# A two-layer decoder on one core: weights of the joint projection split during the first experts, places and weights kept on chip, first experts' products padded to 128 rows, a new last stage

## The chip, the core and the metric

The kernel runs on one core of one Trainium2 chip. Such a core has a matrix engine (TensorE, "PE" in the profile; its weight loads are listed apart as "PEld"), VectorE ("DVE"), ScalarE ("ACT"), GpSimd ("POOL") and SyncE ("SP"), which here only starts transfers. The engines run programs of their own and meet at semaphores; transfers between memory and the chip are carried by 16 DMA engines, which all engines' queues share. The metric is the device time of one execution in microseconds.

## The reference

A decoder of two layers works on T = 2048 tokens (8 sequences of 256) of 512 features in float32. Each layer has three blocks, and each block ends in a layer norm of the sum with its input. Of the six blocks the change touches the third, the fourth and the sixth:

```python
# third: 64 experts, 8 per token, at most 128 tokens each, hidden size 192
dest = jnp.where(pos < CAP, slot_expert * CAP + pos, E * CAP)      # a place per token and choice
hmid = silu(xb @ w_gate) * (xb @ w_up)                             # xb: [64, 128, 512]
yb = hmid @ w_down                                                 # 192 -> 512
out = out.at[slot_token].add(yb[dest] * topk_w)
# fourth: selective scan, per sequence of 256
xs, z = split(x @ W_in.T)                                          # 512 -> 2 x 1024, the joint projection
u = silu(causal_conv4(xs)); dt_r, B, C = split(u @ W_x.T)          # 128, 16, 16
dt = softplus(dt_r @ W_dt.T + b_dt); A = -exp(A_log)
h = exp(dt * A) * h + dt * B * u                                   # 1024 x 16 states, over time
y = ((h * C).sum(states) + u * D) * silu(z);  return y @ W_out.T
# sixth: 4 experts, 2 per token, 512 tokens each; their rows are weighted, added to x and normed
```

## The kernel before

The stages run one after another. Each is a function that opens a `Space` of buffers and semaphores; when it closes, the semaphores are cleared and all engines meet at a barrier, so no instruction of a stage starts ahead of it. Inside a stage each engine has its own program (`@block.sync`, `gpsimd`, `scalar`, `vector`, `tensor`), and the order on an engine is the order in which it is written. The letters in the profile's names are the stages: c1 the first routing (printed as `c_`, like the experts), c2 the first experts, d1 the joint projection, d2 the scan, f1 to f3 the second routing, experts and mixing.

**First routing** (`norm_route`, line 1124). Tokens are normed, eight experts are picked for each and places counted. SyncE stores the normed tokens, and per group the places and weights, into device memory.

**First experts** (`moe0_experts`, line 1401). A loop of eight rounds with U = 8 experts each, and eight buffers for the weights (`gu`, `wd`) and the gathered tokens (`xb`). Per expert TensorE turns the tokens round (line 1509, four transposes), makes the gate and up products (1517, four matmuls), turns the hidden product round (1524 and the line after it, two transposes, of 128 and of 64 features) and makes the output product (1531, 1532: one matmul over 128 rows of `hT`, one over 64). ScalarE copies the turned tokens (1466) and applies SiLU; VectorE multiplies gate by up, copies the turned hidden product in two pieces and copies the output (1495), which GpSimd stores to `slots_y`; GpSimd also gathers the tokens (1442). SyncE loads an expert's weights, 1 MB, as soon as the product that used the buffer is done. A round drains at its end: the loop on TensorE has U + 3 steps.

**Joint projection** (`mix_project`, line 1654). First the 16 chunks of `W_in` (each 128x512) are loaded by SyncE, copied by ScalarE into a rounded part `w_hi`, and the rest `w_lo` is made by VectorE. On VectorE these chunks alternate with the mixing of the first batch: GpSimd gathers the eight experts' rows of a half batch into `g` (line 1792, by the places loaded into `pl`), and VectorE adds each with its weight to `xm` (1886). Norm, transposes and the split of the tokens into `x_hi` and `x_lo` follow, and then the first product (1982: three matmuls for each of w_hi·x_hi, w_hi·x_lo, w_lo·x_hi). Eight batches of 256 tokens run through `project`, where batch b's products stand beside the mixing of batch b + 1 and the step sizes of batch b - 1. The step sizes need one buffer pair for all batches (`v_sb`, `r_sb`); `biased` (1822 and 1823) fills them from the matmul `step` and first waits until the stores of the batch before are done; `logs` takes Exp and Ln on ScalarE, and VectorE makes dt and dt·u, which SyncE stores (1729). After the last batch these steps run alone. ScalarE there also starts the loads of the first batch's B and C, spread over all partitions (`FirstBC`, 2 MB each on chip).

**Scan** (`ssm1_scan`, line 2026). It opens with loads: dt·u, dt and u of the first batch (line 2107 on), A, D, the output weights. ScalarE takes Exp of A, VectorE negates it and makes eight 128x128 matrices `skip_sb` of D. Then per batch 32 steps: GpSimd multiplies B by dt·u (2175), ScalarE takes the exponentials (2221), VectorE scans (2279, 2281) and multiplies by C in 20 steps (2284), GpSimd in the other 12 (2167), TensorE sums and projects (2337, 2331, 2312). Four buffers lie between GpSimd's product and the scan.

**Second routing** (`moe1_route`, line 2658). Its last result is the table `row_token`, copied from a matmul's output (2842). Places and weights go to device memory in two stores (2717, 2718) of single elements, and SyncE waits for them.

**Last stage** (`gather_mix_norm`, line 1535). A loop of four rounds over four buffers, 16 tiles of 128 tokens: SyncE loads tokens, places and weights of a tile, GpSimd gathers its two rows (1582), VectorE adds them (1619), takes mean and variance (1620, 1622), waits for ScalarE's square root (1592), takes the reciprocal (1624) and scales (1626); ScalarE stores (1595).

Of the kernel before, what the change touches and what calls it, by code (L numbers as in the profile page):

```python
# [8 lines left out]
F32 = mybir.dt.float32  # L9
# [1114 lines left out]
def norm_route(nc, v_sb, router, ident, before, ramp, tokens_of, x_tok, slot_token, places, weights):  # L1124
# [4 lines left out]
    with ExitStack() as phase:  # L1129
# [21 lines left out]
        wk = [m.sb(f"wk{i}", [P, G, K_]) for i in range(BUF)]  # L1151
        pl = [m.sb(f"pl{i}", [P, G, K_], U32) for i in range(BUF)]
# [5 lines left out]
        s_log, s_neg, s_exp, s_A, s_pos, s_pl = (m.sem(n) for n in "log neg exp A pos pl".split())  # L1158
        s_hot, s_pk, s_at, s_named, s_tab = (m.sem(n) for n in "hot pk at named tab".split())
        s_xo = [m.sem(f"xo{i}") for i in range(BUF)]  # L1160
        s_out = [m.sem(f"out{i}") for i in range(BUF)]
# [9 lines left out]
        def _(sp):  # L1171
# [4 lines left out]
            for g in range(GROUPS):  # L1176
# [3 lines left out]
                sp.wait_ge(s_pl, g + 1)  # L1180
                sp.dma_start(rows(places, g), pl[i][:, :, :]).then_inc(s_out[i], 16)
                sp.dma_start(rows(weights, g), wk[i][:, :, :]).then_inc(s_out[i], 16)
            for i in range(BUF):
                sp.wait_ge(s_xo[i], GROUPS // BUF * 16)
                sp.wait_ge(s_out[i], GROUPS // BUF * 32)
# [61 lines left out]
        def _(dve):  # L1247
# [24 lines left out]
            def route(g):  # L1272
                i = g % BUF
# [45 lines left out]
                if g >= BUF:  # L1319
                    dve.wait_ge(s_out[i], g // BUF * 32)  # L1320
                link(nc.vector.tensor_tensor(pl[i][:, :, :], pf[:, :, :], far[:, :, :], ALU.add))
                link(nc.vector.tensor_tensor(ok[:, :, :], ok[:, :, :], wide(wn[:, :], K_), ALU.mult))
                nc.vector.tensor_tensor(wk[i][:, :, :], top[:, :, :], ok[:, :, :], ALU.mult).then_inc(s_pl, 1)
# [77 lines left out]
def moe0_experts(nc, x_tok, slot_token, w_gu, w_down, ident, y_slots):  # L1401
# [3 lines left out]
    with ExitStack() as phase:  # L1405
# [7 lines left out]
        h_sb = [m.sb(f"h{i}", [P, FF]) for i in range(2)]  # L1413
# [6 lines left out]
        s_const = m.sem("const")  # L1420
        s_in = [m.sem(f"in{i}") for i in range(BUF)]
        s_rows = [m.sem(f"rows{i}") for i in range(BUF)]
        s_T, s_xT, s_G, s_g, s_h, s_H, s_hT, s_Y, s_y = (m.sem(n) for n in "T xT G g h H hT Y y".split())
# [4 lines left out]
        def _(sp):  # L1428
            sp.dma_start(ident_sb[:, :], ident).then_inc(s_const, 16)
            with sp.Fori(0, E_ // U) as r:  # L1430
                for j in range(U):
# [4 lines left out]
                    sp.dma_start(wd[q][0:F2, 1, :], w_down[bass.ds(e, 1), P:FF, :].rearrange("e p n -> (e p) n")).then_inc(s_in[q], 16)  # L1436

# [21 lines left out]
        def _(act):  # L1459
            with act.Fori(0, E_ // U) as r:  # L1460
                for s in range(U + 2):
# [5 lines left out]
                    if 1 <= s <= U:  # L1467
# [7 lines left out]
        def _(dve):  # L1475
            with dve.Fori(0, E_ // U) as r:
# [165 lines left out]
F1 = DI1 // P  # L1642


class FirstBC:


    def __init__(self, nc, phase):
# [1490 lines left out]
```

## Time and profile before

| | us |
|---|---|
| median of three runs (lowest, highest) | 4777.92 (4775.51, 4779.34) |
| profiled execution, its own time | 4790.36 |
| span of its trace | 4788.6 |
| first experts, in the span | 2150.1 to 2512 |
| joint projection | 2517.6 to 2906 |
| scan | 2907.8 to 3790 |
| second experts | 4295.4 to 4704 |
| last stage | 4712 to 4788.6 |

Over the span TensorE is busy 82%, VectorE 59%, ScalarE 35%, GpSimd 29%; the mean granted clock of TensorE is 0.914 of full speed. The trace is read as follows. A window row gives, for a stretch of the span, its length, the busy time of PE, PEld, DVE, ACT and POOL in order (with the number of instructions; an engine without any is left out), the granted clock, the DMA engines' busy share and GB/s. A timeline row gives the start in the span, the time that it took, the engine (with "q" the engine's queue that starts transfers), the line, the operation, out<-in, the shapes and how many equal records are taken together (a float32 matmul and its weight load are two records each, so x4 is two matmuls), and in brackets the idle time of the engine before it and what ended it ("issue" where the trace shows nothing that it waited for). A group of the page gives the busy time of all of its instructions, the mean of one in ns and the idle time before them with its main releaser.

### The profile page before, as it was taken

The numbers are of one execution on the slowest core, as the hardware profiler recorded it, in microseconds if no ns is written. First come the engines' busy times: TensorE is split into PE (matmuls) and PEld (weight loads), VectorE is DVE, ScalarE is ACT, GpSimd is POOL, SyncE is SP. The second block draws the span as 40 slices with busy tenths as digits, with TensorE's granted clock in tenths as the row PEclk, the third lists the DMA queues.
The fourth block names the chain that finished last, engine by engine and source line by source line (L and its number), as shares of the span: only waits on it lengthen the run. The fifth ranks groups of instructions, "written<-read, shape, count | busy, mean of one in ns | idle before, by whom it ended". The sixth has DMA issues, their size and how long they took to land. (4 is left out here: it accounts for less than half of the span.)

```text
span 4788.6 us, 61695 instructions
## 1 busy us (share of the span) xinstructions
PE 3915.2 (82%) x19902; PEld 3042.3 (64%) x19902; DVE 2804.6 (59%) x4963; ACT 1669.4 (35%) x3411; POOL 1386.2 (29%) x1202
## 2 busy tenths in 40 slices
PE   7886899989999597759995994787877689839992
PEld 7886777767777475554445873555556467627772
DVE  5554445454544476972227866999999654533335
ACT  4333322232222120042214764555555422203431
POOL 0000000000000005662225525999999500010002
PEclk9998999999999898969997997999999899959996
DMA  3323433443343452119977544222330211023324
GB/s 110 128 93 126 115 90 86 105 111 91 86 105 91 141 165 69 39 46 336 321 246 220 167 148 162 84 84 84 105 128 29 92 45 66 31 82 103 105 96 119
DMA packets 532330, 556.51 MB, mean 116 GB/s; under 512 B 157795, under 2 KB 431523, under 8 KB 526544
## 3 DMA queue, kind: packets, MB, share of 16 engines
q1 hardware_dynamic: 497728, 470.19, 32.2%
q0 software_dynamic: 29632, 75.97, 4.8%
q10 hardware_dynamic: 4816, 8.53, 0.5%
q8 instruction: 69, 1.13, 0.1%
q14 instruction: 85, 0.70, 0.0%
HBM read 440.09 MB, written 135.43 MB: 120 GB/s over the span
## 5 line engine op out<-in xcount | busy, mean ns | idle before, releaser
L2337 PE MATMUL d_py<-d_h,d_ident 128*128 128x256 f32 x2048 | 522.7, 412 | 177.7 <-POOL d_h L2167 155.4
L2175 POOL TENSOR_TENSOR d_dBu<-d_B,d_dtu 128x1024 f32<-128x1024 f32 x256 | 597.1, 2367 | 118.0 <-DMA d_dt<-dt 118.0
L2337 PEld LDWEIGHTS d_py<-d_h,d_ident 128*128 128x128 f32 x2048 | 412.9, 206 | 284.0 <-POOL d_h L2167 184.3
L723 PE MATMUL a_pB<-a_uhi,a_whi 128*128 128x512 f32 x1152 | 484.6, 421 | 44.2 <-DVE a_ulo L610 44.0
L723 PE MATMUL a_pB<-a_uhi,a_wlo 128*128 128x512 f32 x1152 | 455.8, 396 | 0.0
L723 PE MATMUL a_pB<-a_ulo,a_whi 128*128 128x512 f32 x1152 | 454.5, 395 | 0.0
L2221 ACT ACTIVATE d_ph<-d_dt,d_A 128x255 f32<-128x255 f32 x1024 | 425.8, 461 | 0.1
L2281 DVE TENSOR_TENSOR_SCAN d_ph<-d_ph,d_dBu 128x1024 f32<-128x1024 f32 x160 | 365.9, 2287 | 24.5 <-ACT d_ph L2221 12.1
L1058 POOL TENSOR_TENSOR b_kv<-b_c 128x128 f32 (+11 forms) x256 | 100.3, 431 | 774.1 <-DMA b_c<-ctx_turned 770.4
L530 POOL DMA_DIRECT2D a_uraw<-u_feat x48 | 25.8, 539 | 1023.9 <-DVE a_ulo L610 583.8
L723 PEld LDWEIGHTS a_pB<-a_uhi,a_whi 128*128 128x128 f32 x1152 | 218.8, 190 | 110.6 <-DVE a_wlo L614 36.6
L723 PEld LDWEIGHTS a_pB<-a_uhi,a_wlo 128*128 128x128 f32 x1152 | 218.8, 190 | 50.4
L723 PEld LDWEIGHTS a_pB<-a_ulo,a_whi 128*128 128x128 f32 x1152 | 219.6, 191 | 37.8
L2167 POOL TENSOR_TENSOR d_h<-d_h,d_C 128x1024 f32<-128x1024 f32 x96 | 226.3, 2357 | 41.6 <-DVE d_h L2279 41.6
L2279 DVE TENSOR_TENSOR_SCAN d_h<-d_ph,d_dBu 128x1024 f32<-128x1024 f32 x96 | 218.8, 2279 | 4.7 <-ACT d_ph L2221 4.5
L1114 PE MATMUL b_py<-b_kv,b_toe 128*128 128x288 f32 x640 | 165.2, 414 | 46.6 <-POOL b_toe L1065 46.6
L2284 DVE TENSOR_TENSOR d_h<-d_ph,d_C 128x1024 f32<-128x1024 f32 x160 | 195.8, 1224 | 6.6
L696 DVE SCALAR_TENSOR_TENSOR a_W<-a_pG,a_cB,a_M 128x256 f32<-128x256 f32 (+1 forms) x384 | 142.7, 413 | 85.7 <-PE a_pG L744 69.2
L1792 POOL DMA_INDIRECT d_g<-slots_y,d_pl x128 | 148.4, 1159 | 139.5 <-DVE d_xm L1886 89.8
L1517 PE MATMUL c_pG<-c_gu,c_xT 128*128 128x384 f32 x512 | 178.8, 493 | 1.7 <-ACT c_xT L1466 1.7
L1114 PEld LDWEIGHTS b_py<-b_kv,b_toe 128*128 128x128 f32 x640 | 120.4, 192 | 91.3 <-issue 60.3
L614 DVE TENSOR_TENSOR a_wlo<-a_wraw,a_whi 128x1536 fp32r<-128x1536 f32 x48 | 84.4, 1758 | 145.6 <-ACT a_whi L550 135.3
(481 smaller groups left out, 9384.9 us busy)
## 6 DMA issues: line engine op xcount, KB each, us to landing
c_gu<-w_gu SPq DMA_DIRECT2D x64, 768.0 KB, 6.6
a_wraw<-w_bc SPq DMA_DIRECT2D x48, 768.0 KB, 7.5
a_alall<-alpha SPq DMA_DIRECT2D x24, 1024.0 KB, 5.2
c_wd<-w_down SPq DMA_DIRECT2D x64, 256.0 KB, 7.5
slots_y<-c_y POOLq DMA_DIRECT2D x64, 256.0 KB, 7.1
f_w1r<-w SPq DMA_DIRECT2D x64, 256.0 KB, 2.8
f_w2r<-w SPq DMA_DIRECT2D x64, 256.0 KB, 2.9
d_B<-bc SPq DMA_DIRECT2D x7, 2048.0 KB, 14.2
```

The lines of the kernel that those rows point to most:

```text
L696: ins = nc.vector.scalar_tensor_tensor(W[i % 4][:, lo:hi], pG[i % 4][:, lo:hi], cB[at][:, h, 2 * b + a:2 * b + a + 1], M[i % 2][:, lo:hi], ...
L723: ins = nc.tensor.matmul(out, a[:, k, cols], b[:, k, ts], start=(k == 0 and n == 0), stop=(k == F - 1 and n == 2))
L1114: ins = nc.tensor.matmul(py[i][:, o, 0:N], toe[i][:, (o - k) * P:(o - k + 1) * P], kv[i][:, k, :, :].rearrange("p b n -> p (b n)"), start= ...
L1517: ins = nc.tensor.matmul(pG[j % 2][:, 0:2 * FF], xT[j % 2][:, k * P:(k + 1) * P], gu[j % BUF][:, k, :], start=(k == 0), stop=(k == KD - 1))
L1792: pool.indirect_dma_start(g[k][:, :], None, y_slots, bass.IndirectOffsetOnAxis(ap=pl[i][:, c, k:k + 1], axis=0), bounds_check=SLOTS - 1, o ...
L2167: pool.tensor_tensor(h_sb[c % RH][:, :, :], h_sb[c % RH][:, :, :], C_sb[i][:, q * G:(q + 1) * G, :], ALU.mult).then_inc(s_hp, 1)
L2175: pool.tensor_tensor(dBu[c % RB][:, :, :], B_sb[i][:, q * G:(q + 1) * G, :], dtu_sb[i][:, f, :].unsqueeze(1).to_broadcast([P, G, L]), ALU. ...
L2221: ins = nc.scalar.activation(ph[c % 2][:, n, 1:L], dt_sb[i][:, f, 1:L], ACT.Exp, scale=A_sb[:, f, q * G + n:q * G + n + 1])
L2279: nc.vector.tensor_tensor_scan(flat(h), flat(decay), flat(term), 0.0, ALU.mult, ALU.add).then_inc(s_scan, 1)
L2281: nc.vector.tensor_tensor_scan(flat(decay), flat(decay), flat(term), 0.0, ALU.mult, ALU.add).then_inc(s_scan, 1)
L2284: nc.vector.tensor_tensor(h, decay, C_sb[i][:, q * G:(q + 1) * G, :], ALU.mult).then_inc(s_hv, 1)
L2337: ins = nc.tensor.matmul(py[f % 2][:, 0:L], ident_sb[:, :], h_sb[c % RH][:, n, :], start=False, stop=(q == Q - 1 and n == G - 1))
```

## The change

Places and weights of both routings are written into buffers that stay on chip until they are used; their stores and loads go. The eight rounds of the first experts each load one eighth of `W_in` (512 KB), which ScalarE copies into `w_hi` and VectorE subtracts into `w_lo` at the round's end; `w_in1` is laid out anew for this. The hidden product is padded with zeros from 192 to 256 features, so that all transposes and matmuls of the output product have 128 rows. In the projection the splitting is gone, gathers are written out on GpSimd, the last batch takes its step sizes into buffers of other names, in halves behind Ln, with the rectifier on VectorE; B and C of the first batch are loaded from the last batch but one on; what the scan needs first is loaded or made at the projection's end, into the memory of `w_hi` and `w_lo`. The last stage is written anew.

```diff
 # moe0_experts
+        w_raw = m.sb("wraw", [P, 2 * KD * DI1 // (E_ // U)])
 # sync, at the end of each round
+                sp.wait_ge(s_wl, r + 1)
+                sp.dma_start(w_raw[:, :], w_in[bass.ds(r, 1), :, :].rearrange("a p n -> (a p) n")).then_inc(s_raw, 16)
 # scalar, at the end of each round
+                act.wait_ge(s_raw, r * 16 + 16)
+                nc.scalar.copy(piece(w_hi, r), w_raw[:, :]).then_inc(s_wh, 1)
 # vector
+            for i in range(2):
+                nc.vector.memset(h_sb[i][:, FF:2 * P], 0.0).then_inc(s_set, 1)
+            for q in range(BUF):
+                nc.vector.memset(wd[q][F2:P, 1, :], 0.0).then_inc(s_set, 1)
-                        nc.vector.tensor_copy(hT[j % 2][:, 0, :], pH[j % 2][:, 0:P]).then_inc(s_hT, 1)
-                        nc.vector.tensor_copy(hT[j % 2][0:F2, 1, :], pH[j % 2][0:F2, P:2 * P]).then_inc(s_hT, 1)
+                        nc.vector.tensor_copy(hT[j % 2][:, :, :].rearrange("p c t -> p (c t)"), pH[j % 2][:, 0:2 * P]).then_inc(s_hT, 1)
 # vector, at the end of each round
+                dve.wait_ge(s_wh, r + 1)
+                nc.vector.tensor_tensor(piece(w_lo, r), w_raw[:, :], piece(w_hi, r).bitcast(F32), ALU.subtract).then_inc(s_wl, 1)
 # tensor
-                        nc.tensor.transpose(pH[j % 2][0:F2, P:2 * P], h_sb[j % 2][:, P:FF], ident_sb[:, :]).then_inc(s_H, 1)
+                        nc.tensor.transpose(pH[j % 2][:, P:2 * P], h_sb[j % 2][:, P:2 * P], ident_sb[:, :]).then_inc(s_H, 1)
-                        nc.tensor.matmul(pY[j % 2][:, :], hT[j % 2][0:F2, 1, :], wd[j % BUF][0:F2, 1, :], start=False, stop=True).then_inc(s_Y, 1)
+                        nc.tensor.matmul(pY[j % 2][:, :], hT[j % 2][:, 1, :], wd[j % BUF][:, 1, :], start=False, stop=True).then_inc(s_Y, 1)
 # mix_project, sync
-                for dst, src in ((pl, places), (xm, x_in), (wk, weights)):
-            for n, (k, cols) in enumerate(CHUNKS):
-                sp.dma_start(w_raw[n], w_in[k * P:(k + 1) * P, cols]).then_inc(s_w[n], 16)
+            sp.wait_ge(s_pz, NB * F1)
+            sp.dma_start(carried.A[:, :, :], a_log.rearrange("(k p) n -> p k n", p=P), allow_slow_non_contiguous=True).then_inc(carried.raw, 16)
+            sp.dma_start(carried.D[:, :], skip.rearrange("(k p) -> p k", p=P), allow_slow_non_contiguous=True).then_inc(carried.raw, 16)
             step_sizes(LAST - 1)
+            sp.wait_ge(s_out_dtu, 16)
+            sp.dma_start(carried.dtu[:, :, :], dtu_feat[:, :, 0:L].rearrange("k p t -> p k t")).then_inc(carried.streams, 16)
...
 # gpsimd
+                        if b == 0 and c == 0:
+                            pool.wait_ge(s_set, k + 1)
...
 # scalar
-            for n in range(len(CHUNKS)):
-                chunk(n)
+                if isinstance(b, int) and b == LAST - 1:
+                    act.wait_ge(s_out, 16)
...
-            for f in range(F1):
-                biased(LAST, f)
-            logs(LAST)
+            act.wait_ge(s_out_z[1 - LAST % 2], NB // 2 * 16)
+            for f in range(F1):
+                act.wait_ge(s_pd, LAST * F1 + f + 1)
+                nc.scalar.activation(v_last[:, f, :], pd[f % 2][:, 0:L], ACT.Abs, bias=bdt_sb[:, f:f + 1], scale=1.0).then_inc(s_v, 1)
...
+            for h in HALVES:
+                nc.scalar.activation(v_last[:, h, :], v_last[:, h, :], ACT.Ln, bias=one_sb[:, :], scale=1.0).then_inc(s_r, 1)
 # vector
+                nc.vector.tensor_copy(wk[i][:, :, :], weights[:, bass.ds(2 * b, 2), :]).then_inc(s_wk, 1)
-            step_sizes(LAST, 1)
+                nc.vector.tensor_scalar(r_last[:, f, :], pd[f % 2][:, 0:L], bdt_sb[:, f:f + 1], 0.0, ALU.add, ALU.max).then_inc(s_rl, 1)
...
+            for n, h in enumerate(HALVES):
+                dve.wait_ge(s_r, LAST + n + 1)
+                nc.vector.tensor_tensor(r_last[:, h, :], v_last[:, h, :], r_last[:, h, :], ALU.add).then_inc(s_dt, 1)
...
 # ssm1_scan
-            streams(0, 0)
+            sp.dma_start(ident_sb[:, :], ident).then_inc(s_const, 16)
-            act.wait_ge(s_const, 16 * CONSTS)
+            act.wait_ge(carried.ready, F1 + 1)
-            for f in range(F1):
-                nc.vector.tensor_scalar(skip_sb[:, f, :], ident_sb[:, :], D_sb[:, f:f + 1], None, ALU.mult).then_inc(s_skip, 1)
 # moe1_route
-            sp.wait_ge(s_pl, 2)
-            sp.dma_start(places.rearrange("(c p) k -> p c k", p=P), pl[:, :, :], allow_slow_non_contiguous=True).then_inc(s_out, 16)
-            sp.dma_start(weights.rearrange("(c p) k -> p c k", p=P), wk[:, :, :], allow_slow_non_contiguous=True).then_inc(s_out, 16)
-            sp.wait_ge(s_out, 32)
+def mix_out(nc, y_rows, x_tok, pl, wk, out):           # in place of gather_mix_norm
+    BUF, PER = 6, 4
...
+            def scaled(t):                             # scalar, after the root of tile t + 1
+                act.wait_ge(s_shift, t + 1)
+                nc.scalar.activation(o_sb[:, t, :], x_sb[:, t, :], ACT.Identity, bias=shift[:, t:t + 1], scale=sd[:, t:t + 1]).then_inc(s_ln, 1)
+            for t in range(TILES):                     # vector
+                mixed(t)
+                moments(t)
+                if t:
+                    shifted(t - 1)
+            shifted(TILES - 1)
```

## Rows read from the trace of the kernel before

**Rows 1.** Busy time by window, TensorE clock, DMA share, GB/s; two stretches of the first experts.

```profile
2152.00:2222.00 70.00, 58.01 (x193) 30.13 (x194) 13.23 (x39) 14.40 (x26) 20.12 (x24) 0.88 1.02 352
...
2308.00:2351.00 43.00, 42.76 (x145) 21.52 (x145) 11.39 (x32) 9.79 (x18) 12.95 (x16) 1.00 0.95 310
```

**Rows 2.** Timeline of TensorE in one expert: start us, us, instruction [idle before].

```profile
2397.13 1.02 PE L1531 MATMUL c_pY<-c_wd,c_hT 128*128 128x512 f32 x2
...
2398.08 0.29 PEld L1532 LDWEIGHTS c_pY<-c_wd,c_hT 64*128 64x128 f32 x2 [0.76 <-issue]
...
2399.14 0.66 PE L1509 MATMUL c_pT<-c_ident,c_xb 128*128 128x128 f32 x4
```

**Rows 3.** Timeline of TensorE in the scan.

```profile
3016.24 1.88 PE L2312 MATMUL d_po<-d_wo,d_yz 128*128 128x512 f32 x4
...
3017.95 0.59 PE L2331 MATMUL d_py<-d_u,d_skip 128*128 128x256 f32 x2
```

**Rows 4.** Timeline of VectorE and TensorE, end of a round of experts.

```profile
2256.94 0.69 DVE L1495 COPY c_y<-c_pY 128x512 f32<-128x512 f32 x1 [3.31 <-DMA slots_y<-c_y]
...
2259.37 0.27 PE L1524 MATMUL c_pH<-c_ident,c_h 128*128 128x128 f32 x1
```

**Rows 5.** Page, costliest groups: busy us, mean ns | idle before, releaser.

```profile
L2175 POOL TENSOR_TENSOR d_dBu<-d_B,d_dtu 128x1024 f32<-128x1024 f32 x256 | 597.1, 2367 | 118.0 <-DMA d_dt<-dt 118.0
...
L2284 DVE TENSOR_TENSOR d_h<-d_ph,d_C 128x1024 f32<-128x1024 f32 x160 | 195.8, 1224 | 6.6
```

**Rows 6.** Timeline, opening of the joint projection.

```profile
2518.04 4.27 DVE L1878 MEMSET d_g<- 128x512 f32 x8 [0.17 <-issue]
...
2524.83 1.03 POOL L1792 DMA_INDIRECT d_g<-slots_y,d_pl  x1 [0.30 <-issue]
...
2530.89 0.75 DVE L1886 SCALAR_TENSOR_TENSOR d_xm<-d_g,d_wk,d_xm 128x512 f32<-128x512 f32 x1 [3.10 <-DMA d_g<-slots_y,d_pl]
...
2557.00 0.74 DVE L1886 SCALAR_TENSOR_TENSOR d_xm<-d_g,d_wk,d_xm 128x512 f32<-128x512 f32 x1
...
2563.39 0.55 PE L1982 MATMUL d_px<-d_xhi,d_whi 128*128 128x256 f32 x1 [1.45 <-issue]
```

**Rows 7.** Timeline, end of the projection and start of the scan.

```profile
2868.43 0.41 DVE L1924 COPY d_dr<-d_prb 128x256 f32<-128x256 f32 x1
...
2881.86 0.47 ACT L1823 ACTIVATE d_v<-d_pd,d_bdt 128x256 f32<-128x256 f32 x1 [18.01 <-DMA dtu<-d_v]
...
2889.91 1.28 ACT L1829 ACT_TABLE_LOAD   x1
...
2901.17 0.37 SPq L1729 DMA_DIRECT2D dtu<-d_v  x1
...
2907.81 0.39 SPq L2107 DMA_DIRECT2D d_dtu<-dtu  x1
...
2926.01 2.27 DVE L2279 TENSOR_TENSOR_SCAN d_h<-d_ph,d_dBu 128x1024 f32<-128x1024 f32 x1
```

**Rows 8.** Timeline, end of the second routing.

```profile
4281.10 0.95 SPq L2718 DMA_DIRECT2D weights<-f_wk  x1
...
4289.86 0.17 DVE L2842 CAST f_row_token<-f_pR 128x16 uint32<-128x16 f32 x1 [9.22 <-PE f_pR L2874]
...
4295.35 0.35 SPq L2910 DMA_DIRECT2D f_ident<-ident  x1
```

**Rows 9.** Timeline, last stage.

```profile
4713.50 0.91 DVE L1609 MEMSET f_g<- 128x1024 f32 x1 [0.16 <-issue]
...
4781.61 1.53 DVE L1619 SCALAR_TENSOR_TENSOR f_x<-f_g,f_wk,f_x 128x512 f32<-128x512 f32 x2
...
4784.02 0.18 DVE L1622 BATCH_NORM_AGGREGATE f_mv<-f_st 128x2 f32<-128x6 f32 x1 [0.15 <-DVE f_st L1620]
...
4784.56 0.16 DVE L1624 RECIPROCAL f_sd<-f_sd 128x1 f32<-128x1 f32 x1 [0.36 <-ACT f_sd L1592]
...
4785.55 0.34 ACTq L1595 DMA_DIRECT2D out<-f_o  x1
```

More of the change, by code:

```diff
@@ L1 @@
+import math
 from contextlib import ExitStack
@@ L1121, with norm_route @@
 FAR = 1 << 20
-def norm_route(nc, v_sb, router, ident, before, ramp, tokens_of, x_tok, slot_token, places, weights):
+def norm_route(nc, v_sb, router, ident, before, ramp, tokens_of, x_tok, slot_token, pl, wk):
     LN_EPS = 1e-5
@@ L1641, with __init__, cut @@
+                        nc.tensor.matmul(pY[j % 2][:, :], hT[j % 2][:, 1, :], wd[j % BUF][:, 1, :], start=False, stop=True).then_inc(s_Y, 1)
 DI1, N1 = 1024, 16
 F1 = DI1 // P
-class FirstBC:
-    def __init__(self, nc, phase):
+class Carried:
+    def __init__(self, nc, phase, place, end):
         m = Space(nc, "d0", phase)
         self.B, self.C = m.sb("B0", [P, N1, L]), m.sb("C0", [P, N1, L])
-        self.loaded = m.sem("ldB0")
-def mix_project(nc, first_bc, y_slots, x_in, places, weights, ident, w_in, conv_w, conv_b, w_x, w_dt, b_dt, x_tok, u_feat, z_feat, dt_feat, dtu_feat, bc_feat):
+        at = [place]
+        def cut(name, *shape):
+            start, at[0] = at[0], at[0] + 4 * math.prod(shape)
+            return nc.alloc_sbuf_tensor_at("d0_" + name, [P, *shape], F32, offset=start)
+        self.dtu, self.dt, self.u, self.z = (cut(n, F1, L) for n in ("dtu", "dt", "u", "z"))
+        self.wo, self.skip, self.A, self.D = cut("wo", F1, D), cut("skip", F1, P), cut("A", F1, N1), cut("D", F1)
+        assert at[0] <= end
+        self.loaded, self.streams, self.u_in = m.sem("ldB0"), m.sem("ldstreams0"), m.sem("ldu0")
+        self.raw, self.exped, self.ready = m.sem("ldA"), m.sem("expA"), m.sem("ready")
@@ L1657, in mix_project @@
+def mix_project(nc, carried, y_slots, x_in, places, weights, ident, w_hi, w_lo, conv_w, conv_b, w_x, w_dt, b_dt, a_log, skip, x_tok, u_feat, z_feat, dt_feat, dtu_feat, bc_feat):
     LAST = NB - 1
@@ L2156, in spread_ready, with streams_ready @@
         def spread_ready(eng, k, i):
-            eng.wait_ge(first_bc.loaded, 32)
+            eng.wait_ge(carried.loaded, 32)
             if i or not first(k):
                 eng.wait_ge(s_B[i], (k + i) * 32)
+        def streams_ready(eng, k, i):
+            eng.wait_ge(carried.streams, 32)
+            if i or not first(k):
+                eng.wait_ge(s_dt[i], (k + i) * 32)
         @block.gpsimd
@@ L2655, with moe1_route @@
 FAR = 1 << 20
[L2658 removed]
+def moe1_route(nc, x_feat, w_router, b_router, before, ramp, tokens_of, ident, digits, digits_int, row_token, pl, wk):
     ROUNDS, TRIALS = 10, 7
```

390 lines of the change are left out of this document (178 added, 212 removed).

## The prediction

> **What bounds the kernel now.** The program runs its stages one after another on one core, with a barrier between two stages, so no single engine bounds it: each stage has its own limit, and each boundary a stretch in which one small chain runs alone. I read the busy table and the 40 slices of the page first (to find the stages), then the busy time of every engine by round inside the first experts, then the timeline at each boundary that the diff touches.
>
> In the experts TensorE is the limit. A round of eight experts has 42.76 busy of 43.00 us in 145 matmul records at clock 1.00, while DMA is busy 0.95 and moves 310 GB/s; one row stands for six rounds of the same 43.00 us [rows 1]. DMA is a close second: while the eight buffers fill it is at 1.02 and 352 GB/s [rows 1]. Inside one expert the reader should see the 64-row step. Its weight load starts together with its matmul at 2398.08, after 0.76 us of idleness, 0.95 after the 128-row one began, and the next transposes start 1.06 later: 2.01 us for the two output products [rows 2]. Two 128-row products of the same width elsewhere take 3017.95 - 3016.24 = 1.71 us, load included [rows 3].
>
> Around the experts the boundaries are latency chains. The projection's first matmul waits until 2563.39 for sixteen gathers that share VectorE with the splitting of weights [rows 6]. Behind its last batch ScalarE waits 18.01 us for a store to free a buffer, and the scan that follows starts at 2926.01, 18.2 us after its stage began at 2907.81 [rows 7]. The second routing ends in a slow store [rows 8]. The last stage is one serial loop per tile [rows 9].
>
> **The change, part by part.** Differences are taken in the profiled execution (span 4788.6, time 4790.36) and subtracted from the median, 4777.92; the 12 us between them are the same for both kernels, I assume.
>
> *Padding to 128 rows.* It takes the exposed load away: 2.01 - 1.71 = 0.30 us an expert [rows 2, 3], 2.4 a round, 64 x 0.30 = 19.2 us in all. The longer second transpose, the eight memsets of weights and two of products and the one wide copy in place of two cost nothing: the memsets run while TensorE waits for the first loads, the copy is on VectorE, which is mostly idle here.
>
> A rule speaks against this. The Trainium skill (TensorE: Matmul & The Clock Gate, "The mechanism" in Part 3) says that a weight load overlaps matmuls in flight only where the row groups differ. By it, 64 rows and 128 rows overlap in part, as do 128 and 128, so padding would free nothing. The pair of full-row products is against it: 1.71 us leave no room for a load in the open [rows 3].
>
> *Splitting W_in inside the experts.* Each round gains one load of 512 KB, one ScalarE copy and one VectorE subtraction of 128x1024. DMA: a round moves 43.00 us x 310 GB/s = 13.3 MB [rows 1], then 13.9; in 40.6 us that is 341 GB/s, against 352 seen at saturation [rows 1]. So the limit passes from TensorE to nearly a tie. VectorE: the subtraction (1.22, the nearest row of that shape and type [rows 5]) stands behind the last output copy of the round, which ends late because it waits for a store (2256.94 + 0.69), and ahead of the first product of the next round, whose transpose starts at 2259.37 [rows 4]. 1.74 us of slack are there now; the faster TensorE takes 0.6 of it (two experts), the subtraction 1.2 and its waits and those of the product behind it some 0.4: a stall of 0.5, or up to 1.4 where the store ends later still; I take 0.8 in seven rounds, 5.6 us. The ScalarE copy falls where ScalarE idles. SyncE now waits, ahead of the next round's loads, for the subtraction; behind that wait stands the load that needs the first product of the next round anyway, later by some microseconds. Sum for the experts: -19.2 + 5.6, and +3 for the tie in DMA: **-11**, bounds -18 (no tie, half the stall) and 0 (DMA holds 43.0 us a round).
>
> *The projection's opening.* Sixteen weight chunks (load, copy, subtraction) go; the gathers start after the first of eight memsets (2518.04 + 4.27 / 8) instead of after all eight and a load of the places, at 2524.83 - 1.33 = 2523.5 [rows 6]. GpSimd issues one every 1.03 + 0.30 = 1.33 us [rows 6]: the sixteenth starts at 2518.6 + 15 x 1.33 = 2538.5. A gather takes between 3 and 7.4 us to be used (the longest is the first one of now, behind the weight loads: 2523.5 to 2530.89 [rows 6]); with 4 MB less in the queues I take 4.7: last mix at 2543.2. From the last mix (2557.00) to the first product (2563.39) are 6.4 us, unchanged: 2549.6, against 2563.39: **-13.5**, bounds -15 and -11.
>
> *The projection's loop.* Adds one tiny copy (0.16 for one of 128x1 [rows 9]) and a wait on VectorE per batch, some 0.35 us, and removes two small loads. VectorE does not fill a batch; the two broadcast loads of B and C move ahead of the last two batches and share DMA with the gathers: +0.5, bounds 0 and +4.
>
> *The projection's end.* The step matmuls wait for the copy that begins at 2868.43 in both kernels. Then today: the wait to 2881.86 (13 us for the store of the batch before), 8.05 us for eight tiles with two ScalarE passes each (to 2889.91), 11.26 us to the last store's issue (2901.17), 6.64 to the next stage (2907.81) [rows 7]. New: other buffers, so the first pass starts at about 2869.6; one pass on ScalarE and one on VectorE, between 0.5 and 1.0 us a tile, I take 0.65: 5.2 us; the logarithms and products in halves 10.5 (four products of 1.22 [rows 5] begin after the first half): the issue is at 2885.3, 15.9 earlier. The first batch's streams (3 MB), read back at 2869 to 2882, are ahead of these stores; B and C (4 MB) are gone from the same place, so I add 0.5 only. The next stage starts at 2892.4.
>
> *The scan's start.* GpSimd waited for the streams (118.0 us of idleness ended by them [rows 5]) and ScalarE for constants. Both are on chip now: the first scan needs one GpSimd product (2.37 [rows 5]) and about 1.2 more: 3.5 after the start, 14.7 less than 18.2. Together -30.1. But VectorE used to find three products of GpSimd ready when it started, and loses that lead: GpSimd, with 256 such products of 2.37 and half-sums beside them, is nearly as full as VectorE, so the lead may not come back: +2.5 (0 to 7, three products at the most [rows 5]). The skip multiplies move to GpSimd and sit beside VectorE's passes: +1. **-26.6**, bounds -30 and -19.
>
> *Second routing.* The store issued at 4281.10 ends the stage; the next begins at 4295.35, though the last result was there at 4290.03 [rows 8]. At most these 5.3 us are to be had; a barrier of some 1.2 (0 to 2.3) remains: **-4.1**, bounds -5.3 and -3. The first routing's stores end before its table does: 0.
>
> *Last stage.* Six memsets of 0.91 + 0.16 from 4713.50 - 1.07 [rows 9] end at 4718.9, with the first gathers landed; then each tile costs VectorE 2.59 (4781.61 to 4784.02 + 0.18 [rows 9]) and 0.45 for two tiny operations of the tile before (0.16 each [rows 9] and the gaps between): 16 x 3.04 = 48.6. GpSimd needs 32 x 1.33 = 42.6 from 4713.5 and stays ahead. The last reciprocal, the scaling now on ScalarE and the issue take 1.9, and store and end 3.05 as now (4785.55 to 4788.6 [rows 9]): 4772.5 against 4788.6, -16; with 4 MB of tokens loaded at once beside the first gathers **-15.5**, bounds -17 and -11.
>
> Sum: -11 - 13.5 + 0.5 - 26.6 - 4.1 - 15.5 = -70.2: **4707.7 us**.
>
> **The rivals.** *DMA takes over in the experts.* Transfers need 341 GB/s and have 310 to 352 [rows 1]; GpSimd's output stores wait in the same engines. At some 325 GB/s a round takes 42.8 and the stage gains 1, not 11: 4718. For it: 0.95 busy already. Against: 352 over 70 us.
>
> *Padding frees nothing.* By the mechanism that no load is ever hidden behind a matmul of overlapping rows, TensorE keeps 43.0 us a round and pays for VectorE's piece: +5.6 instead of -11: 4724. That is the rule of the page named above; rows 3 speak against it.
>
> *The early reads hold up the last stores.* B, C and the first streams, 7 MB, go into the queues ahead of the last stores; if some 3 MB are still there when these are issued, they cost 3 MB / 352 GB/s [rows 1] = 8 us: 4716. Against: most of it has 12 us or more to drain.
>
> *Slower: the weight piece comes late.* ScalarE waits for each piece at the end of a round, in front of the next round's copies. It is issued after the last subtraction, some 31 us before that point. Were its landing over 31 us, TensorE would stand still in each of eight rounds; from 40 us on the kernel is slower than before, and at 50 us it is 8 x 19 - 70 = +82: 4860. Against: the longest transfer of that stage that I saw takes under 10.
>
> **How the numbers follow.** Forecast 0.66 (4707.7); DMA takes over 0.15; padding frees nothing 0.10; early reads 0.06; slower 0.03. The bounds of the parts do not fall together: the sum of the good ends is -85 (4693), of the bad ends -40 (4738). Range: 4690 to 4738, which takes in the two likeliest rivals, and the runs' own 4 us. About 0.2% (10 us) is what a measurement of this kernel tells from no change. Faster by more 0.95, within 0.02, slower 0.03.
>
> **What would show it.** In the profile after: the 64-row step gone and two 512-wide products in 1.71 us; a round of 40.6 to 42.5 us with DMA near 1.0, and a stall of TensorE at each round's first transpose of products; first projection product some 32 us after its stage starts, instead of 46; no ScalarE wait of 18 us behind the last batch; first scan 3.5 us after its stage; last stage 60 us instead of 76. Wrong would be: rounds still of 43 us; the gathers of the opening landing later than 5 us; GpSimd bounding the scan from its start.

## The result, and the profile after

The changed kernel takes 4706.47 us (median of four runs, 4698.86 to 4707.91) against 4777.47 us: ratio 0.9848, 95% interval 0.9831 to 0.9865, 71 us less. Forecast were 4707.7 us. The total fits; its terms do not, and that is what the rest is about. The runs before_again, unpad, heavy, bc_late and bc_mid below are one execution each: they are read by their stages, not by their whole time.

The trace records when the semaphores are cleared between two stages (below: the clearing). Cut there, the stages of two traces of each kernel (the second ones are from the runs before_again and after_again below) are, in us:

| stage | before | before again | after | after again | mean difference | forecast |
|---|---|---|---|---|---|---|
| all ahead of the first experts | 2149.3 | 2145.0 | 2141.9 | 2140.7 | -5.9 | 0 |
| first experts | 367.5 | 367.3 | 345.1 | 345.5 | -22.1 | -11 |
| joint projection | 390.3 | 390.3 | 369.2 | 370.2 | -20.5 | -28.4 |
| scan | 887.4 | 888.4 | 873.8 | 872.3 | -14.9 | -11.2 |
| linear attention | 403.8 | 403.1 | 406.5 | 406.4 | +3.0 | 0 |
| second routing | 96.1 | 95.6 | 91.7 | 91.9 | -4.0 | -4.1 |
| second experts | 416.3 | 416.3 | 416.8 | 414.3 | -0.8 | 0 |
| last stage | 76.9 | 77.8 | 56.9 | 57.3 | -20.3 | -15.5 |

(The forecast's -26.6 is split: -15.4 in the projection's end, -11.2 in the scan.) The stages from the first experts on add up to -79.6, the forecast to -70.2.

The busy time by window (window; length, busy us of PE, PEld, DVE, ACT and POOL, clock, DMA share, GB/s) shows a round of experts, now 40.15 to 40.3 us long (one of them 40.9), to set beside the second of [rows 1]:

```profile
2295.00:2335.00 40.00, 39.76 (x145) 22.84 (x144) 11.92 (x25) 10.74 (x19) 12.99 (x16) 1.00 1.03 369
2335.00:2376.00 41.00, 40.76 (x147) 23.21 (x147) 12.51 (x27) 10.74 (x19) 12.98 (x16) 1.00 1.03 363
```

TensorE is as full as before and does the same 145 matmul records in 3 us less; DMA is now at 1.03. The timeline of the two output products, beside [rows 2], and of a round's end, beside [rows 4]:

```profile
2249.00 1.02 PE L1541 MATMUL c_pY<-c_wd,c_hT 128*128 128x512 f32 x2
2249.43 0.19 PEld L1542 LDWEIGHTS c_pY<-c_wd,c_hT 128*128 128x128 f32 x1 [0.24 <-issue]
...
2250.72 0.60 PE L1519 MATMUL c_pT<-c_ident,c_xb 128*128 128x128 f32 x4
...
2242.52 0.60 PE L1519 MATMUL c_pT<-c_ident,c_xb 128*128 128x128 f32 x4
...
2243.01 0.69 DVE L1502 COPY c_y<-c_pY 128x512 f32<-128x512 f32 x1 [3.63 <-DMA slots_y<-c_y]
...
2243.62 1.22 DVE L1504 TENSOR_TENSOR w_lo<-c_wraw,w_hi 128x1024 f32 x1
...
2244.75 0.35 DVE L1490 TENSOR_TENSOR c_h<-c_g,c_pG 128x192 f32<-128x192 f32 x1
...
2245.54 0.27 PE L1534 MATMUL c_pH<-c_ident,c_h 128*128 128x128 f32 x1
```

The load of the second product now starts 0.43 us after the first matmul, under it, and the two products take 2250.72 - 2249.00 = 1.72 us. At the round's end the subtraction stands where the forecast put it, and its successor ends at 2245.10, just before TensorE wants it: the first transpose of a product comes 3.02 us after the round's first transposes, as in the kernel before (2256.35 to 2259.37). No stall in this round. Over the seven rounds' ends the trace shows TensorE waiting once for the product behind the subtraction (waits of TensorE from 2170 to 2480; engine, tile and line <- releaser: us in all, times, longest):

```profile
PE c_pH L1534 <- DVE c_h L1490: 0.6, 1, 0.6
```

The timeline of the projection's opening, end and the scan's start, beside [rows 6, 7]:

```profile
2487.74 4.27 DVE L1797 MEMSET d_g<- 128x512 f32 x8 [5.27 <-PEq L40]
...
2489.03 1.06 POOL L1707 DMA_INDIRECT d_g<-slots_y,c_places  x1 [6.86 <-DVE d_g L1797]
...
2514.07 0.75 DVE L1814 SCALAR_TENSOR_TENSOR d_xm<-d_g,d_wk,d_xm 128x512 f32<-128x512 f32 x1 [0.59 <-DMA d_g<-slots_y,c_places]
...
2515.96 1.28 ACT L1722 ACT_TABLE_LOAD   x1 [39.65 <-DVE d_mv L1821]
...
2521.97 0.58 PE L1916 MATMUL d_px<-d_xhi,w_hi 128*128 128x256 f32 x1 [1.40 <-DVE d_xlo L1834]
...
2829.73 0.42 DVE L1848 COPY d_dr<-d_prb 128x256 f32<-128x256 f32 x1
...
2831.28 0.47 ACT L1785 ACTIVATE d_z<-d_pd,d_bdt 128x256 f32<-128x256 f32 x1 [6.13 <-PE d_pd L1961]
...
2833.75 1.05 ACT L1785 ACTIVATE d_z<-d_pd,d_bdt 128x256 f32<-128x256 f32 x2 [1.20 <-PE d_pd L1961]
...
2838.52 1.28 ACT L1788 ACT_TABLE_LOAD   x1
...
2849.20 0.38 SPq L1690 DMA_DIRECT2D dtu<-d_z  x1
...
2856.88 0.36 SPq L2059 DMA_DIRECT2D d_ident<-ident  x1
...
2859.59 2.29 DVE L2207 TENSOR_TENSOR_SCAN d_h<-d_ph,d_dBu 128x1024 f32<-128x1024 f32 x1 [2.54 <-POOL d_dBu L2113]
```

From the stage's beginning to the first product are now 34.9 us instead of 46.6. But from the last mix to it are 7.90 us instead of 6.39, and a load of ScalarE's table for the square root is new on that way. ScalarE no longer waits 18 us for a store, but between pairs of tiles of 128 features it waits for TensorE. The first scan starts 2.7 us after its stage's first transfer instead of 18.2.

The second routing (beside [rows 8]) and the last stage (beside [rows 9]):

```profile
4228.25 0.17 DVE L2767 CAST f_row_token<-f_pR 128x16 uint32<-128x16 f32 x1 [9.21 <-PE f_pR L2799]
4229.53 0.34 SPq L2835 DMA_DIRECT2D f_ident<-ident  x1
...
4655.82 0.75 DVE L3024 SCALAR_TENSOR_TENSOR f_x<-f_g,f_weights,f_x 128x512 f32<-128x512 f32 x1 [3.20 <-DMA f_g<-rows_y,f_places]
...
4693.75 0.75 DVE L3025 SCALAR_TENSOR_TENSOR f_x<-f_g,f_weights,f_x 128x512 f32<-128x512 f32 x1
...
4696.39 0.75 DVE L3025 SCALAR_TENSOR_TENSOR f_x<-f_g,f_weights,f_x 128x512 f32<-128x512 f32 x1
```

Behind the routing's last result only the barrier is left, 1.1 us to the next stage's first transfer. A tile of the last stage costs VectorE 4696.39 - 4693.75 = 2.64 us; ahead of the first it waits 3.20 us for gathers.

### The profile page after: what moved, and what is told of

Its sections match the earlier page's. It is cut to its first block and busy times, and to the rows that moved or that the text cites. A ratio compares the mean times of both kernels' runs of the same rounds, so it can differ in the third digit from the quotient of the medians.

```text
span 4703.3 us, 60923 instructions
## 1 busy us (share of the span) xinstructions
PE 3908.7 (83%) x19902; PEld 3067.3 (65%) x19902; DVE 2800.1 (60%) x4912; ACT 1673.7 (36%) x3409; POOL 1396.9 (30%) x1211
## 5 line engine op out<-in xcount | busy, mean ns | idle before, releaser
L2209 DVE TENSOR_TENSOR_SCAN d_ph<-d_ph,d_dBu 128x1024 f32<-128x1024 f32 x160 | 366.0, 2287 | 25.2 <-POOL d_dBu L2113 12.4
L1707 POOL DMA_INDIRECT d_g<-slots_y,c_places x128 | 150.4, 1175 | 126.0 <-DVE d_xm L1814 80.9
```

Source lines behind the costliest of these rows:

```text
L1707: pool.indirect_dma_start(g[k][:, :], None, y_slots, bass.IndirectOffsetOnAxis(ap=places[:, 2 * b + c, k:k + 1], axis=0), bounds_check=SLO ...
L2209: nc.vector.tensor_tensor_scan(flat(decay), flat(decay), flat(term), 0.0, ALU.mult, ALU.add).then_inc(s_scan, 1)
```

## The experiments

**before_again: how far does a stage repeat?**

> The kernel before once more, for its trace. The profiled execution of the prediction took 4790.36 us against a median of 4777.9. Theory A, the 12 us are chance in stages that the change does not touch: experts (first instruction of the stage to the first of the next) again 367.5 us, projection 390, scan 887, last stage 77, each within 1.5 us, and the stages ahead of the experts some 8 us shorter than 2150. Theory B, the first trace was slow where the change works: the four touched stages together 8 to 12 us shorter than 1721.7, and the rest as before.

It took 4786.64 us, and the four stages add up to 1723.9 us against 1722.1: theory B falls, the touched stages repeat within 1.1 us. The part ahead of the experts was 4.3 us shorter, not 8. Over all traces of this study that part took from 2137.9 to 2149.3 us, and the trace of the prediction has the longest; only the end of its code, the first routing, differs between the kernels, and that takes 117.4 to 118.2 us in every trace. The 12 us between the profiled execution and the median are thus for a good part chance there; taking them as common to both kernels was wrong. Two traces of one kernel agree to 1.5 us or better in the four stages, but that is not the limit: in pad_alone (next) the projection, in which nothing was changed, took 387.3 us, 3.0 less than in both traces of the kernel before, and the second experts took 414.0 to 417.2 us over all traces. A difference under 3 us is shown only where a row shows its cause or several traces repeat it.

**pad_alone: does the padding free TensorE?** The kernel before with the padding and nothing else:

```diff
-                        nc.tensor.matmul(pY[j % 2][:, :], hT[j % 2][0:F2, 1, :], wd[j % BUF][0:F2, 1, :], start=False, stop=True).then_inc(s_Y, 1)
+                        nc.tensor.matmul(pY[j % 2][:, :], hT[j % 2][:, 1, :], wd[j % BUF][:, 1, :], start=False, stop=True).then_inc(s_Y, 1)
```

and the memsets, the full second transpose and the single copy that this needs.

> The kernel before with the padding to 128 rows alone. Theory, the exposed load of the 64-row step goes: 1.72 us for the two output products instead of 2.01, the experts' stage 345 to 349 us instead of 367.5, the whole 19 to 22 us faster than before. Rival, no load hides behind a matmul of overlapping rows, so padding frees nothing: the stage stays at 367 to 368 us, the whole within 3 us. Rival, part of the 22.4 us of the changed kernel comes from something else in it: the stage at 350 to 362 us.

4757.73 us, ratio 0.9958 (0.9941 to 0.9975), 21.2 us less; the stage took 344.6 us. The theory holds, and the padding alone gives all that the changed kernel gains in this stage. The rule that the prediction takes from the Trainium skill (TensorE: Matmul & The Clock Gate, "The mechanism" in Part 3) would have kept 367 us, and the measurement decides against it here. That section of the Trainium skill also lets a load into the background weight buffer go ahead of matmuls in flight, which the prediction left out. In these traces the loads that are exposed are those that change the number of rows, and the full-row pair hides its own: the load of the 64-row step starts with its matmul [rows 2], and so does the 128-row load of the transposes behind it, which take 0.66 us [rows 2] instead of 0.60 in the changed kernel. That second load in the kernel before, and a window of one round of pad_alone:

```profile
2399.13 0.42 PEld L1509 LDWEIGHTS c_pT<-c_ident,c_xb 128*128 128x128 f32 x4 [0.76 <-issue]
...
2323.00:2363.50 40.50, 40.26 (x147) 23.08 (x147) 11.37 (x26) 10.00 (x19) 12.79 (x17) 1.00 0.99 349
```

**unpad: the same from the other side.** In the changed kernel the second output product goes over 64 rows again, as in the line marked "-" above.

> The changed kernel with the second output product over 64 rows again (all else, the padded transposes too, stays). Theory, splitting W_in in the rounds is free and the 64-row step costs 0.30 to 0.35 us an expert: the experts' stage back to 364 to 368 us. Rival, the pieces cost stalls or transfer time that a faster TensorE hides: more than 370 us. Rival, the 64-row step is not the cause: 345 to 350 us.

The stage took 367.4 us: 22.2 us for the rows of one matmul, 0.35 us an expert. With the pieces of W_in in it the stage is as long as in the kernel before without them, so the pieces cost nothing even there.

```profile
2290.00:2333.00 43.00, 42.76 (x145) 21.52 (x144) 12.08 (x25) 10.74 (x19) 12.99 (x16) 1.00 0.99 328
```

**heavy: is a DMA share of 1.03 the limit?** One more megabyte in each round:

```diff
+                sp.wait_ge(s_more, r * 16)
...
+                sp.dma_start(more[:, :, :], w_in[0:2, :, :].rearrange("a p n -> p a n")).then_inc(s_more, 16)
```

> The changed kernel with 1 MB more loaded in each round of experts, into a buffer that nobody reads. A round then moves some 15.4 MB, which in 40.4 us is 382 GB/s against the 357 that the changed kernel shows. Theory, transfers are at their limit and the 512 KB piece just fits: rounds of 42.5 to 43.5 us, the stage 15 to 22 us longer than 344.8. Rival, a busy share of 1.03 is not the limit: rounds of 40.4 us, the stage within 2 us.

The stage took 363.1 us, 18 more. From the last output copy of one round to that of the next are 40.0 us at first, then 42.3, 42.2, 43.7, 44.6 and 43.7: the buffers loaded ahead carry a round, then transfers set the pace. The rate stays where it was, and it is TensorE that has gaps, most of them for weights (a window, and the waits of TensorE from 2170 to 2480):

```profile
2293.00:2336.00 43.00, 39.79 (x143) 22.43 (x142) 12.08 (x25) 10.74 (x19) 12.99 (x16) 1.00 1.03 357
...
PE c_pT L1524 <- DMA c_wd<-w_down: 15.9, 11, 1.8
```

So transfers are at their limit in the changed kernel, and the piece of 512 KB just fits beside a round of 40.15 us. The rival that DMA takes over was thus close; but of the 3 us that the forecast charged for it little was due: of the six traces with this stage's code, four have it 0.1 to 1.0 us longer than pad_alone, x_early and bc_mid 2.1 and 2.2.

**bc_late and bc_mid: what do the moved loads of B and C cost?** bc_late starts them after the last batch, as the kernel before does; bc_mid in `project(LAST)` instead of `project(LAST - 1)`:

```diff
-                if isinstance(b, int) and b == LAST - 1:
+                if isinstance(b, int) and b == LAST:
                     act.wait_ge(s_out, 16)
```

> The changed kernel with the loads of B and C back behind the last batch, where the kernel before has them. In the changed kernel the first products of the last two batches are 40.5 us apart instead of 38.1, and the loop from the first product to the last copy of dr takes 307.8 us instead of 305.0. Theory, these loads sit in front of the gathers of the last batch: 38.1 us again and the loop 305.3 us; in exchange they stand beside the last stores, and the stage's end (last copy of dr to the scan's first instruction, 27.1 us) or the scan's start (3.3 us) grows by 1 to 8 us. Rival, the batch is longer for another reason (the copies of weights, the streams): 40.5 us stays.

> The changed kernel with the loads of B and C one batch later, at the start of the last batch, where no gathers are left. Theory, they cost only what they take from gathers: first products 38.1 us apart, the loop 305.3 us, the end 27.1 and the scan's start 3.3 us as in the changed kernel: 2.4 us less in all. Rival, the 4 MB then meet the last batch's stores and the first streams: the end or the scan's start 2 us longer or more.

In both the first products of the last two batches are 38.1 us apart again: the 2.4 us were the loads beside the gathers. In bc_late the loop takes 305.6 us, but from the last store to the next stage are 9.3 us instead of 7.7, and the stage takes 369.4 us against 369.2 and 370.2: moving the loads forward is worth nothing, the 4 MB cost the same in either place. In bc_mid the loop takes 310.3 us and the stage 371.9; the loads hold up a store that a buffer waits for. The waits of ScalarE around its last batch (engine, tile and line <- releaser: us in all, times, longest):

```profile
ACT d_v L1738 <- DMA dtu<-d_v: 5.8, 1, 5.8
```

The changed kernel has no such wait there. The theory of bc_mid falls, its rival holds in another place than it named.

**combo: four small terms at once, in four places.**

```diff
+            nc.scalar.activation(warm[:, :], one_sb[:, :], ACT.Sqrt, bias=eps_sb[:, :], scale=1.0)
...
+        four = pd + px
...
-                nc.tensor.matmul(pd[f % 2][:, 0:L], wdt_sb[:, f * P:(f + 1) * P], dr_sb[:, :], start=True, stop=True).then_inc(s_pd, 1)
+                nc.tensor.matmul(four[f % 4][:, 0:L], wdt_sb[:, f * P:(f + 1) * P], dr_sb[:, :], start=True, stop=True).then_inc(s_pd, 1)
...
+                if n == 1:
+                    sp.wait_ge(s_mixed, 1)
...
-        self.nc.clear_and_free_semaphores(self.sems)
-        self.nc.all_engine_barrier()
+        if self.sems:
+            self.nc.clear_and_free_semaphores(self.sems)
+            self.nc.all_engine_barrier()
```

> The changed kernel with four edits in four places, each read in its own stretch. A square root of a constant ahead of the first one, so that the table of that function is loaded early: last mix to first product of the opening 6.4 us instead of 7.9 (theory: the table load of 1.28 us was exposed; rival: it is not on the chain, 7.9). Four output buffers of TensorE instead of two for the last batch's step sizes: first to last pass there 4.4 to 5 us instead of 7.2 (theory: the ring of two buffers sets the pace; rival: ScalarE or VectorE does, 6.5 or more). The last stage loads three of its four megabytes only after the first tile is mixed: first mix 7 us after the stage's first transfer instead of 9.8 (theory: the tokens stand in the way of the first gathers; rival: the gathers take that long by themselves). No barrier for the four groups of buffers that hold no semaphore: linear attention starts 0.35 us behind the clearing instead of 1.35. All theories together: 7 to 8 us less than the changed kernel, some 4699; all rivals: within 1.5.

4693.40 us (4691.88 to 4694.79), ratio 0.9821 (0.9805 to 0.9837). Beside it the changed kernel itself:

> The changed kernel once more, beside the kernels of this call, as the measure for them and for how far stages repeat: experts 345, projection 369 to 371, scan 873, linear attention 406, last stage 57 us, the whole 4702 to 4709.

4708.77 us (4702.01 to 4710.59). So combo beats both kernels, by 86.2 and by 15.4 us. That is twice the 7 to 8 us expected, with one of the four theories worth nothing: between the traces the projection is 3.7 to 4.7 us shorter and linear attention 3.6, which goes in part with TensorE's clock (below); the rest stays open. Read in its places:

- Opening: from the last mix to the first product 6.59 us instead of 7.90. The table load was exposed. In the kernel before it stood at 2554.05, under the splitting of weights, and the prediction moved the splitting without asking what it covered.
- Step sizes of the last batch: from the first pass to the last 5.46 us (4.22 in x_early, which has the same edit) against 6.74 and 7.54. Two causes lie in this. At nearly the same granted clock, 0.54 and 0.55, the passes took 8.06 us with two buffers (unpad) and 5.46 with four. And the clock itself differs from trace to trace: in this stretch a matmul record takes 0.63 us at the lower of TensorE's two levels (1.2 GHz) and 0.38 at the upper (2.4 GHz), and with two buffers the passes took 6.74 us at a mean of 0.78, with four 4.22 at 0.70. Ahead of this stretch TensorE is at the upper level and mostly idle while `d_dr` is made (busy 0.96 of the 5.20 us up to 2830.20 in the changed kernel). With four buffers at the lower level ScalarE still waits 0.38 us a tile for TensorE; in x_early these waits end where the clock rises. The windows of the step matmuls (changed kernel, unpad, combo, x_early) and one such wait in combo:

```profile
2830.20:2838.10 7.90, 6.11 (x16) 3.27 (x16) 3.31 (x8) 3.39 (x8) 4.17 (x8) 0.78 1.02 310
2851.60:2860.50 8.90, 7.58 (x16) 3.84 (x16) 3.56 (x8) 3.38 (x8) 4.16 (x8) 0.54 1.03 314
2823.80:2830.60 6.80, 6.74 (x16) 5.08 (x16) 3.17 (x7) 3.29 (x8) 4.16 (x8) 0.55 1.00 297
2827.20:2832.80 5.60, 5.50 (x16) 4.08 (x16) 3.12 (x8) 3.23 (x8) 4.18 (x8) 0.70 1.00 281
...
2826.77 0.47 ACT L1789 ACTIVATE d_z<-d_px,d_bdt 128x256 f32<-128x256 f32 x1 [0.38 <-PE d_px L1967]
```

- Last stage: 57.1 us, as long as before the edit. The first mix comes 6.5 us after the stage's first transfer instead of 9.8, and the gain is given back two tiles on: VectorE has one long wait for gathers in either kernel, 3.2 us at the first tile in the changed kernel, 3.8 at the third here (the expectation of x_early calls it the fourth).

```profile
4639.23 0.75 DVE L3032 SCALAR_TENSOR_TENSOR f_x<-f_g,f_weights,f_x 128x512 f32<-128x512 f32 x1
...
4648.17 0.75 DVE L3032 SCALAR_TENSOR_TENSOR f_x<-f_g,f_weights,f_x 128x512 f32<-128x512 f32 x1 [3.79 <-DMA f_g<-rows_y,f_places]
```

- Linear attention: 402.8 us instead of 406.4. VectorE's idle time at the boundary ahead of it (changed kernel, then combo; in the kernel before it is 9.04):

```profile
3732.08 0.06 DVE L2424 MEMSET e_eps<- 128x1 f32 x1 [10.03 <-PEq L40]
...
3723.20 0.06 DVE L2430 MEMSET e_eps<- 128x1 f32 x1 [9.06 <-PEq L41]
```

Three groups of buffers without a semaphore close here in the changed kernel: `w_hi`, `w_lo`, and the one that now holds places and weights beside the token table (in the kernel before it closed ahead of the projection). Each closing is a barrier of 0.33 us, even without a semaphore. That is 1.0 of the 3.0 us. The other 2 go with TensorE's granted clock: by the trace's clock records it is at its lower level (1.2 GHz) for 93.1 and 92.5 us of this stage in the two traces of the kernel before, for 99.3 and 99.2 in those of the changed kernel, for 88.8 in combo and for 98.3 in x_early, which starts as early as combo and took 405.5 us: beside the changed kernel, with nearly the same clock, that is the barriers' 0.9. What sets the clock's share is open.

**x_early: can the last stage's tokens be had for nothing?** They are loaded behind the last weights of the second experts:

```diff
+            for n in range(4):
+                sp.dma_start(x_all[:, n * 4:(n + 1) * 4, :], x_tok[n * 4 * P:(n + 1) * 4 * P, :].rearrange("(c p) n -> p c n", p=P)).then_inc(s_all, 16)
```

> The four edits before, but the 4 MB of tokens for the last stage are now loaded behind the last weights of the second experts, into a buffer that outlives that stage, and the last stage loads none. In the kernel with the loads held back until the first mix the first mix came 3.3 us earlier and the fourth tile then waited 3.8 us for its gathers: nothing gained. Theory, the tokens and the gathers compete for transfer time, wherever in the stage the tokens are loaded: without them the first mix comes 6.5 us after the clearing plus 0.4 and no later tile waits, the last stage takes 53 to 54 us instead of 57.1, the second experts stay at 414 to 417, the whole 4689 to 4691. Rival, GpSimd's 32 gathers at 1.33 us set the pace: later tiles wait for gathers again and the stage stays at 56 to 57 us. Rival, the 4 MB meet the second experts' last stores and that stage grows by 3 us or more.

The last stage took 53.4 us, the second experts 414.2: the theory holds for the stage, and no tile waits longer than 0.2 us any more (waits of VectorE in the last stage for gathers, us in all):

```profile
DVE f_x L3030 <- DMA f_g<-rows_y,f_places: 0.2, 1, 0.2
```

The whole, 4695.15 us (4691.12 to 4698.56), on another chip, cannot be told from combo's 4693.40 and is not the 4689 to 4691 expected: the 3.7 us are in the stage, and stages that the edit doesn't touch moved as much the other way (experts 346.6 against 345.0, linear attention 405.5 against 402.8).

## Why the prediction was right, and where it was not

**Padding, right, and a seventh too small.** 1.72 us for the pair stands against the forecast's 1.71. The measured gain is 0.35 us an expert where the forecast took 0.30; 64 x 0.05 = 3 us of the miss. It ended the step where the next transposes begin, but these pay too: their load changes the rows back, and the four take 0.66 us instead of 0.60.

**The splitting inside the experts, wrong by some 8 us.** The forecast charged 5.6 us for stalls behind the subtraction and 3 for transfers, 8.6 in all; beside pad_alone the stage is 0.5 and 1.0 us longer in the two traces. The step that failed is "the faster TensorE takes 0.6 of it": the slack of 1.74 us is counted from a copy that waits for a store, and that store moved forward with everything else (the copy starts 0.49 us after the round's first transposes, before it was 0.59). Over the seven rounds' ends the slack was 1.0 to 2.8 us in the two traces of the kernel before, and it is 1.45 to 2.2 in those of the changed kernel. The subtraction and its successor need some 1.4 of it: they fit, but in a round with a late store only just, and once they cost 0.6. The transfers did reach their limit, as the rival said, but just at the length of the new round. The rival of the late weight piece did not come about: none of ScalarE's eight copies of a piece waited, each some 28 to 29 us behind its load's issue. Its counter-argument was misread, though: "under 10" us is the median of that stage's slowest loads, single ones took up to 18.1 (issued at 2161.0 in the kernel before).

**Opening, right, 2 us short.** The last mix comes 27.0 us after the clearing; the forecast's 2543.2 is 26.4 on that scale (the stage of the kernel before begins at 2516.8). The first gather was used 5.6 us after its issue, the sixteenth 3.6, where 4.7 was taken. The term "6.4 us, unchanged" failed: the table load was under the work that the change took away.

**Loop, inside its bounds.** 307.76 instead of 305.04 us, +2.7, where +0.5 was forecast with bounds 0 and +4. The 2.4 us of the loads of B and C come back at the end (bc_late), so the move is a zero, which the forecast did not see.

**The projection's end, right in kind, 3.2 us short.** The wait of 18 us is gone. From the last copy of dr (`d_dr`, which the step matmuls read) the forecast went to the next stage in 24.0 us; measured are 27.2 (2829.73 to 2856.88), and 28.1 in after_again. The term that was mis-sized is the tile: put at 0.65 us, it takes 7.2 / 8 = 0.9, in after_again 1.0, since TensorE has two buffers that two engines now read, and is at its lower clock for part of this stretch (combo). From the last store's issue on it takes 7.7 instead of 6.6 us, but the early reads do not hold it up: in the 2.4 us ahead of the last two stores the DMA engines move nothing. These two, of 1 MB each, are now issued 1.3 us apart instead of 2.3 (2901.17 in [rows 7], 2849.20 above), and from the first of them to the clearing are 8.3 us in either kernel. So the early reads, one of the prediction's rivals, cost nothing here. The first of the two stores (before, then changed) and the window ahead of it:

```profile
2898.84 0.37 SPq L1729 DMA_DIRECT2D dt<-d_r  x1
...
2847.94 0.38 SPq L1690 DMA_DIRECT2D dt<-d_u  x1
...
2845.50:2847.90 2.40, 0.00 (x0) 0.00 (x0) 2.37 (x3) 1.33 (x2) 0.97 (x1) 0.50 0.00 0
```

**The scan, 3.7 us better.** Its start was forecast at 3.5 us and took 2.7. The lost lead of GpSimd, +2.5, and the skip matrices beside VectorE, +1, are hardly seen: from the first to the last scan are 847.8 and 846.3 us, in the kernel before 845.8 and 846.7. VectorE's waits for GpSimd in the scan are 12.4 us (before 11.8):

```profile
DVE d_ph L2209 <- POOL d_dBu L2113: 12.4, 17, 1.1
```

**Second routing, right** (4.0 against 4.1).

**Last stage, 4.8 us better.** The term that failed is the tile: 2.59 us was taken from start to end of a chain in the old loop, with its waits of 0.15 us between dependent operations, and 0.45 added for two tiny ones. In the new order these run in each other's shadow, and the tile takes 2.64 in all: 16 x 0.40 = 6.4 us. Against that, "with the first gathers landed" failed: 3.2 us of wait (2.6 and 0.9 at the first two tiles in after_again), and x_early shows that the tokens cause it.

**A term that was missing:** linear attention, +3.0 us, for code that the change does not touch. 1.0 of them is shown (the barriers), the rest goes with the clock, whose cause is open.

**The sum.** That the total came out within 1.2 us is luck. Single stages gain from 8 us less to 11 us more than their terms, and from the experts on they gain 79.6 us together where 70.2 was forecast. The traces of the two kernels are another 5.9 us apart in the part ahead; that is chance, since pad_alone, with the code of the kernel before there, has the shortest of all. So the traces say 85 us and the timed medians 71. The traced executions of the kernel before lay 12.4 and 7.7 us above the medians of the runs beside them, those of the changed kernel 1.2 and 6.8 below, while the forecast took the distance as the same for both. Why the timed runs are nearer to each other is open: they leave no trace to cut into stages.

## What to carry to other kernels

Before work is moved off an engine, list what ran beneath it: the table load beneath the splitting and the lead of one engine over another were both covers, and one of them cost what it had hidden. Move a transfer only out of a stretch in which transfers are the limit: B and C, and the tokens of the last stage, cost the same or more wherever they stood beside gathers and stores, and the tokens cost nothing that could be seen behind the last weights of the stage ahead (414.2 us there, among 414.0 to 417.2 over all traces). Where a step changes the number of rows of a matmul, look for the weight load that starts with its matmul instead of under the one ahead of it, at the step and behind it; padding with zeros can be cheaper than the smaller step.

## What was not expected of the hardware

- The weight load of the 64-row step starts with its matmul after 0.76 us of idleness [rows 2], that of the 128-row step under the matmul ahead of it; twice the rows take 0.35 us less an expert (unpad).
- At a DMA share of 1.03 and some 357 GB/s 512 KB more a round than the padded kernel alone loads cost 0.1 to 2.2 us over the whole stage of eight rounds; a megabyte on top of that cost 18 / 8 = 2.3 us a round.
- Three closings of groups without a semaphore cost 1.0 us at one boundary (9.06 against 10.03 us of idleness).
